# An RWKV and coupled-FFN kernel on eight cores: the prefix's share of the numerator made in the logarithm on GpSimd and ScalarE, and the own value product placed behind the values of tile 3

## The diff under test

- `scan_p_weight` (two scans of 512) and `prefix_share` (one multiplication of 1024) go from VectorE. The share's logarithm is made on GpSimd: token distance times decay (`decay_by_token`, two halves, placed behind the last normalisation), less the running maximum (`less_maximum`), less the cut exponent of `ex[STATE_Y]` (`less_cut`). ScalarE takes its exponential in two halves (the new `prefix_share`), with the initial maximum as the bias.
- On ScalarE the cutting of the exponents of `STATE_Y` is separated from their exponential and moves ahead of the `TOKEN_W` weights; `y_exps` of `STATE_Y` waits for `less_cut`.
- TensorE's own value product moves from between the transposes of tile 2 and the keys of tile 1 to behind the values of tile 3. Its mixed input gets a buffer of its own (`own_v_mix`), its product goes to the PSUM pair C, and the pairs of the values of tiles 4 to 7 change. The copy of its product out of PSUM (`store_own(1)`) moves on ScalarE from behind the first logit to behind the `TOKEN_W` weights.

```diff
         xt_own = sb("xt_own", M, 1 + TN)
         MIXED = 3
         mixed = sb("mixed", MIXED, M, TN)
+        own_v_mix = sb("own_v_mix", M, TN)
         v_high = sb("v_high", NT - SPLIT, M, TN, dt=F32R)
         v_low = sb("v_low", NT - SPLIT, M, TN, dt=F32R)
         w_v_high = sb("w_v_high", M, C, dt=F32R)
...
 
         ex = [flat(xn_stage[:, i, :, :]) for i in range(2)] + [mixed[:, i, :, :] for i in range(2)]
         STATE_W, TOKEN_W, STATE_Y, TOKEN_Y = range(4)
-        O, PN, Q, PW = range(4)
-        scans = [prev_v[:, i, :, :] for i in range(4)]
+        O, PN, Q = range(3)
+        scans = [prev_v[:, i, :, :] for i in range(3)]
         rel, b2v, num = [prev_v[:, 4 + i, :, 0:TN] for i in range(3)]
         bv = kv[:, 0, :, :]
-        p_share = rel
+        p_share = prev_v[:, 3, :, 0:TN]
         den = flat(x_all[:, 1, :, :])
         rec = den
         y = num
...
         s_b2v = sem("b2v_done")
         s_q = sem("q_scanned")
         s_p = sem("p_scanned")
-        s_pw = sem("p_weight_scanned")
+        s_tw = sem("decay_by_token_ready")
+        s_log = sem("p_share_log_steps_done")
+        s_cut = sem("y_exponents_cut")
         s_aq = sem("aq_done")
         s_ap = sem("ap_done")
         s_den = sem("den_done")
...
         def k_pair(n):
             return PAIR_A if n and n % 2 == 0 else PAIR_B
 
-        V_PAIR = {0: PAIR_A, 1: PAIR_C, 2: PAIR_A, 3: PAIR_B, 4: PAIR_C, 5: PAIR_A, 6: PAIR_B, 7: PAIR_A}
+        V_PAIR = {1: PAIR_C, 2: PAIR_A, 3: PAIR_B, 0: PAIR_C, 4: PAIR_A, 5: PAIR_B, 6: PAIR_A, 7: PAIR_B}
         R_PAIR = PAIR_C
         O_PAIR = PAIR_C
 
...
                 pool.wait_ge(s_vhigh, n - SPLIT + 1)
                 G.tensor_tensor(low_v(n), mixed_v(n), high_v(n).bitcast(F32), ALU.subtract).then_inc(s_vlow, 1)
 
+            def decay_by_token():
+                pool.wait_ge(s_dist, 16)
+                pool.wait_ge(s_vmix, M * 4)
+                pool.wait_ge(s_negdecay, 1)
+                for m in range(M):
+                    G.tensor_scalar(p_share[:, m, :], distance, float(TN - 1), decay[:, m:m + 1], ALU.add, ALU.mult
+                                    ).then_inc(s_tw, 1)
+
+            def less_maximum():
+                pool.wait_ge(s_tw, M)
+                pool.wait_ge(s_o, M)
+                G.tensor_tensor(p_share, p_share, scans[O][:, :, 0:TN], ALU.subtract).then_inc(s_log, 1)
+
+            def less_cut():
+                pool.wait_ge(s_log, 1)
+                pool.wait_ge(s_cut, M)
+                G.tensor_tensor(p_share, p_share, ex[STATE_Y], ALU.subtract).then_inc(s_log, 1)
+
             pool.wait_ge(s_vec, 16)
             G.tensor_scalar(one_minus[:, :], vecs[:, K_MIX:K_MIX + 2 * M], -1.0, 1.0, ALU.mult, ALU.add
                             ).then_inc(s_omix, 1)
...
             layer_norm(5)
             layer_norm(6)
             layer_norm(7)
+            decay_by_token()
             pool.wait_ge(s_rscale, M)
             G.tensor_tensor(d_own, d_own, xt_own[:, :, 0:TN], ALU.add).then_inc(s_radd, 1)
             pool.wait_ge(s_wvhigh, 1)
...
                             ).then_inc(s_wvlow, 1)
             for n in range(SPLIT, NT):
                 low_part(n)
+            less_maximum()
+            less_cut()
 
         @block.scalar
         def _(act):
...
                                  ).then_inc(s_relu, 1)
                 act.wait_ge(s_relu, M * (i + 1))
                 S.activation(ex[kind], ex[kind], ACT.Exp, scale=-1.0).then_inc(s_ex, 1)
+
+            def cut_exponents(kind, sign, start):
+                act.wait_ge(s_rel, 1)
+                for m in range(M):
+                    S.activation(ex[kind][:, m, :], rel[:, m, :], ACT.Relu, scale=sign, bias=start[:, m:m + 1]
+                                 ).then_inc(s_cut, 1)
+
+            def y_exps(i, kind):
+                act.wait_ge(s_cut, M * (i + 1))
+                if kind == STATE_Y:
+                    act.wait_ge(s_log, 2)
+                S.activation(ex[kind], ex[kind], ACT.Exp, scale=-1.0).then_inc(s_ex, 1)
+
+            def prefix_share():
+                act.wait_ge(s_log, 2)
+                act.wait_ge(s_init, 1)
+                for m in range(M):
+                    S.activation(p_share[:, m, :], p_share[:, m, :], ACT.Exp, bias=scans[O][:, m, 0:1]
+                                 ).then_inc(s_share, 1)
 
             def global_act(i):
                 act.wait_ge(s_gp, i + 1)
...
             store_shares(2)
             act.wait_ge(s_const, 1)
             tanh_logit(0)
-            store_own(1)
             S.preload_act_table_set(EXP_LN_SET)
             act.wait_ge(s_wv, 16)
             S.copy(w_v_high[:, :, :], w_kvr[:, 1, :, :]).then_inc(s_wvhigh, 1)
...
             scan_weights(0, STATE_W, -1.0, decay_pos)
             act.wait_ge(s_merge, 4)
             S.activation(cand_exp[:, :, :], cand_rel[:, :, :], ACT.Exp).then_inc(s_mexp, 1)
+            cut_exponents(STATE_Y, -1.0, vecs[:, FIRST:FIRST + M])
             scan_weights(1, TOKEN_W, 1.0, decay)
+            store_own(1)
             exponentials(7)
-            scan_weights(2, STATE_Y, -1.0, vecs[:, FIRST:FIRST + M])
-            scan_weights(3, TOKEN_Y, 1.0, neg_first)
+            y_exps(0, STATE_Y)
+            prefix_share()
+            cut_exponents(TOKEN_Y, 1.0, neg_first)
+            y_exps(1, TOKEN_Y)
 
             S.preload_act_table(ACT.Gelu)
             gelu1(1)
...
             def own_mix(w):
                 dve.wait_ge(s_own, 1)
                 for m in range(M):
-                    V.scalar_tensor_tensor(out=mixed[:, ring(0, w), m, :], in0=d_own[:, m, :],
+                    V.scalar_tensor_tensor(out=(mixed[:, ring(0, 0), m, :], own_v_mix[:, m, :])[w], in0=d_own[:, m, :],
                                            scalar=scalar((K_MIX, V_MIX)[w], m), in1=xt_own[:, m, 0:TN],
                                            op0=ALU.mult, op1=ALU.add).then_inc(s_mix0, 1)
 
...
                     dve.wait_ge(s_first, 5)
                 if n == 2:
                     dve.wait_ge(s_kown, M)
-                elif n == 3:
-                    dve.wait_ge(s_vown, M)
                 elif n > 3:
                     dve.wait_ge(s_kp, M * (n - 3))
                 for m in range(M):
...
 
             def prefix_y(m):
                 dve.wait_ge(s_pp, m + 1)
-                dve.wait_ge(s_share, m + 2)
+                dve.wait_ge(s_share, M + m + 1)
                 dve.wait_ge(s_loc, 1)
                 V.scalar_tensor_tensor(out=y[:, m, :], in0=p_share[:, m, :], scalar=p_prefix[:, m:m + 1],
                                        in1=num[:, m, :], op0=ALU.mult, op1=ALU.add).then_inc(s_y, 1)
...
 
             def scan_starts():
                 V.memset(scans[PN][:, :, 0:1], 0.0).then_inc(s_start, 1)
-                V.memset(scans[PW][:, :, 0:1], 1.0).then_inc(s_start, 1)
-
-            def scan_p_weight():
-                dve.wait_ge(s_ex, 1)
-                dve.wait_ge(s_start, 2)
-                for m in range(M):
-                    V.tensor_tensor_scan(scans[PW][:, m, 1:1 + TN], ex[STATE_W][:, m, :],
-                                         scans[PN][:, m, 0:1].to_broadcast([P, TN]), scans[PW][:, m, 0:1],
-                                         ALU.mult, ALU.add).then_inc(s_pw, 1)
 
             def token_values():
                 dve.wait_ge(s_kv, 2 * M)
...
                 V.tensor_tensor(bv, ex[TOKEN_Y], kv[:, 1, :, :], ALU.mult).then_inc(s_bv, 1)
 
             def scan_p():
+                dve.wait_ge(s_start, 1)
                 dve.wait_ge(s_b2v, 1)
                 for m in range(M):
                     V.tensor_tensor_scan(scans[PN][:, m, 1:1 + TN], ex[STATE_W][:, m, :], b2v[:, m, :],
...
                 dve.wait_ge(s_bv, 1)
                 V.tensor_tensor(num, num, bv, ALU.add).then_inc(s_num, 1)
 
-            def prefix_share():
-                dve.wait_ge(s_pw, M)
-                dve.wait_ge(s_relu, 4 * M)
-                V.tensor_tensor(p_share, ex[STATE_Y], scans[PW][:, :, 0:TN], ALU.mult).then_inc(s_share, 1)
-
             def r_over_den():
                 dve.wait_ge(s_rec, 1)
                 dve.wait_ge(s_rt, M)
...
                 dve.wait_ge(s_rr, 1)
                 dve.wait_ge(s_num, 1)
                 V.tensor_tensor(num, num, rec[:, :, :], ALU.mult).then_inc(s_loc, 1)
-                dve.wait_ge(s_share, 1)
+                dve.wait_ge(s_share, M)
                 for m in range(M):
                     V.tensor_tensor(p_share[:, m, :], p_share[:, m, :], rec[:, m, :], ALU.mult).then_inc(s_share, 1)
 
...
             update(0)
             weighted_v(2)
             weighted_v(3)
-            scan_p_weight()
             weighted_v(4, (0,))
             token_values()
             weighted_v(4, (1,))
...
             denominator()
             turn(1)
             update(1)
-            prefix_share()
             local_numerator()
             weighted_v(6, (0,))
             r_over_den()
...
```

(15 more changed lines are left out.)

## The program it belongs to

```python
xn = layernorm(x)
xx = shift_by_one_token(xn)
k = (xn * mix_k + xx * (1 - mix_k)) @ Wk.T
v = (xn * mix_v + xx * (1 - mix_v)) @ Wv.T
r = (xn * mix_r + xx * (1 - mix_r)) @ Wr.T
w, u = -exp(time_decay), time_first
def step((p, q, o), (kt, vt)):                 # over the tokens
    no = maximum(o, u + kt)
    A, B = exp(o - no), exp(u + kt - no)
    y = (A * p + B * vt) / (A * q + B)
    no2 = maximum(w + o, kt)
    A2, B2 = exp(w + o - no2), exp(kt - no2)
    return (A2 * p + B2 * vt, A2 * q + B2, no2), y
s = (sigmoid(r) * scan(step, k, v)) @ Wo.T
g = silu(coupled_ffn(xn))     # 3 cycles of a 4-layer net, gelu between, then a turn
out = x + s * g
```

## Where the time went without the edit

| what | value |
|---|---|
| time, median of 3 runs (lowest to highest) | 112.91 us (112.33 to 124.44) |
| the profiled execution, its own time | 112.67 us |
| its span on the slowest core (all cores) | 110.9 us (108.2 to 110.9) |
| TensorE matmul busy | 99.0 us, 89% |
| VectorE busy | 94.2 us, 85% |
| ScalarE busy | 73.5 us, 66% |
| GpSimd busy | 36.1 us, 33%; nothing after 60.5 us |
| chain that ended last, by engine | VectorE 31%, TensorE 30%, ScalarE 23%, issue 7%, DMA 6% |
| granted TensorE clock of the slowest core | 0.995 |

### Its profile

How to read it: one execution, slowest core, us unless ns; L and a number is a source line. 1 busy time by engine, 2 the same in 40 slices (tenths; PEclk the granted TensorE clock), 3 DMA queues, 4 the chain that set the end, 5 groups by cost and what they waited for, 6 DMA issues and landing times.

```text
span 110.9 us, 1262 instructions; the slowest of 8 cores (108.2 to 110.9 us)
## 1 busy us (share of the span) xinstructions
PE 99.0 (89%) x326; PEld 50.9 (46%) x326; DVE 94.2 (85%) x236; ACT 73.5 (66%) x127; POOL 36.1 (33%) x67
## 2 busy tenths in 40 slices
PE   3986999979999997979999999999999999998800
PEld 3976554343454534346444454444344554643200
DVE  0159899999957999999697999999999489999990
ACT  4104959577756679499979479999922499635620
POOL 3022533989988094935688000000000000000000
PEclk9999999999999999999999999999999999999998
DMA  1979999950000000000000000000000005000013
GB/s 20 187 231 310 323 303 369 334 186 0 6 0 6 0 0 0 0 0 0 0 0 0 3 0 0 6 0 0 0 0 0 0 0 185 4 0 0 0 46 143
DMA packets 3190, 7.38 MB, mean 67 GB/s; under 512 B 480, under 2 KB 752, under 8 KB 3184
## 3 DMA queue, kind: packets, MB, share of 16 engines
q1 hardware_dynamic: 3008, 7.28, 20.8%
q10 hardware_dynamic: 176, 0.04, 0.2%
HBM read 6.79 MB, written 0.52 MB: 66 GB/s over the span
## 4 chain that ended last, share of the span: by engine, by line
DVE 31%; PE 30%; ACT 23%; issue 7%; DMA 6%; SPq 0%; DVEq 0%; ACTq 0%
PE ps L1041 12%; DMA x_all<-x 6%; DVE mixed L703 5%; DVE x_all L706 5%; DVE stats L661 4%; PE ps L1072 4%; PE ps L997 4%; PE ps L1015 3%; DVE weight L730 2%; DVE mixed L687 2%; ACT mixed L529 2%; ACT xn_stage L529 2%; ACT weight L514 2%; DVE xn_stage L675 2%; ACT xn_stage L532 2%
## 5 line engine op out<-in xcount | busy, mean ns | idle before, releaser
L1041 PE MATMUL ps<-mixed,w_kvr 128*128 128x512 f32 x56 | 25.0, 592 | 0.0
L1072 PE MATMUL ps<-x_all,w_kvr 128*128 128x512 f32 x40 | 18.4, 599 | 0.0
L661 DVE BATCH_NORM_STATS2 stats<-x_all 128x6 f32<-128x256 f32 x32 | 11.3, 411 | 6.5 <-DMA x_all<-x 6.5
L1041 PEld LDWEIGHTS ps<-mixed,w_kvr 128*128 128x128 f32 x56 | 10.2, 190 | 11.0 <-issue 10.0
L477 ACT ACTIVATE prev_v<-ps,one_minus 128x512 f32<-128x512 f32 x14 | 9.6, 688 | 6.4 <-PE ps L997 6.3
L412 POOL TENSOR_SCALAR xn_stage<-x_all,neg_mean,rstd 128x256 f32<-128x256 f32 x24 | 13.4, 571 | 1.0 <-issue 1.0
L703 DVE SCALAR_TENSOR_TENSOR mixed<-ps,vecs,weight 128x512 f32<-128x512 f32 x14 | 10.4, 741 | 2.1 <-ACT weight L479 2.1
L997 PE MATMUL ps<-ident,xn_stage 128*128 128x128 f32 x64 | 9.2, 277 | 3.0 <-DVE x_all L706 1.6
L1072 PEld LDWEIGHTS ps<-x_all,w_kvr 128*128 128x128 f32 x40 | 7.4, 190 | 8.2 <-issue 8.1
L997 PEld LDWEIGHTS ps<-ident,xn_stage 128*128 128x128 f32 x64 | 7.1, 141 | 8.2 <-issue 4.9
L722 DVE CUSTOM_DVE_ANT_0 weight<-ps,far 128x512 f32<-128x512 f32 x14 | 9.2, 682 | 1.8 <-PE ps L1041 1.8
(11 more groups left out here) (153 smaller groups left out, 173.0 us busy)
## 6 DMA issues: line engine op xcount, KB each, us to landing
x_all<-x SPq DMA_DIRECT2D x7, 512.0 KB, 11.1
x_all<-x SPq DMA_DIRECT2D x2, 256.0 KB, 5.3
x_all<-x_own_t SPq DMA_DIRECT2D x1, 512.0 KB, 3.4
out<-h SPq DMA_DIRECT2D x2, 256.0 KB, 2.1
w_c<-cn_w_p SPq DMA_DIRECT2D x1, 256.0 KB, 7.9
w_kvr<-wk_p SPq DMA_DIRECT2D x1, 256.0 KB, 8.3
w_kvr<-wv_p SPq DMA_DIRECT2D x1, 256.0 KB, 9.6
r_tanh<-distance_in SPq DMA_DIRECT2D x1, 256.0 KB, 10.6
```

Of the source, the lines that this page charges most:

```text
L661: V.bn_stats(stats[:, n, k, :], raw(n, k)).then_inc(s_stat, 1)
L1041: last = mm(ps[:, k_pair(n) + m, :], w_kvr[:, 0, k, columns], mixed[:, ring(n, 0), k, :], start=(k == 0), stop=(k == M - 1))
L1072: last = mm(bank, w_kvr[:, 1, k, columns], mixed_v(n)[:, k, :], start=(k == 0), stop=(k == M - 1))
```

## Measured

Run time stayed within half a per cent, up by 0.46%.

The changed kernel takes 112.97 us (median of 20 runs) against 112.45 us for the kernel before: ratio 1.0046, 95% interval 1.0029 to 1.0062. It is slower by half a microsecond, clear of noise and far inside 2%.

The account below looks back on a forecast made before the run. The prediction took TensorE and ScalarE before the second layer of cycle 1 as the bound: 0.8 us later there, less 0.2 us from VectorE, about 0.6 us slower, 113.4 us, range 111.6 to 115.0.

Parts of the forecast that it names:

- The early stretch gives 2.3 us, not 3.5: At 24 to 34 us, removing the own value product closes VectorE's three gaps; mix of tile 3 starts about 2.3 us earlier.
- TensorE returns the product whole, about 1.2 us later with 0.2 us of slack: At 60 to 81 us TensorE is full: 3.5 less 2.3, about 1.2 us later at cycle 1's second layer, 0.2 slack.
- ScalarE's table load 0.7 us later: At 60 to 81 us, copies and exponentials 2.6 plus wait 0.4 less 2.3: Gelu table load about 0.7 us later.
- Both engines together put the layer 0.8 us later: At the second layer of cycle 1 (80.81 us before), TensorE and ScalarE together cause some 0.8 us delay.
- VectorE's 3.7 us are worth 0.2 us: In the later chain, VectorE losing two scans and one whole-tile multiplication gains perhaps 0.2 us.
- GpSimd has time for its steps: GpSimd is idle and can take the steps added to it; no size given.
- The other side, 3.5 us carried to the end: Rival: ScalarE not bound to wait, early 3.5 us and VectorE's relief reach the end, about 110.5 us; chance of faster 0.14.

## Looking back

### Why the prediction was right, and where its terms were off

The main cause of the outcome: the own value product, moved behind the values of tile 3, stands in front of the second layer of cycle 1 (the middle one of the coupled net's three cycles), where TensorE has no gap. It brings 3.43 us there (from the product's first matmul to that of the next work), and taking it out of the early stretch gave 2.45 us. Counted from the mix of tile 2, the second layer starts at 56.32 us instead of 55.61 us, and the kernel's last VectorE operation ends 0.50 us later, as the time does (112.97 against 112.45 us). With the product moved and nothing else changed that layer came at the same 56.34 us. The share's new exponentials fill ScalarE up to nearly the same moment but did not set it: with them left out of the changed kernel the layer did not move (56.36 us). With the product left out it came 1.14 us earlier; with product and exponentials left out, 2.36 us earlier, and the whole kernel took 110.70 us, 0.9858 of the kernel before.

- **The early stretch gives 2.3 us, not 3.5.** Right. The keys of tile 1 came 3.54 us earlier, but the mix of tile 3 followed that of tile 2 by 6.36 us instead of 8.81 us, so 2.45 us. VectorE's three waits (0.31, 0.90 and 1.11 us) were nearly all there was to take.
- **TensorE returns the product whole, about 1.2 us later with 0.2 us of slack.** Right in kind and slightly too large. The prediction took the product at 3.5 us, and gave its two halves as 1.88 us each; their lines in the kernel before read 1.88 and 1.98 us. Where it was moved it cost 3.43 us. 3.43 less 2.45 is 0.98 us, and 0.71 us arrived, so 0.27 us was slack.
- **ScalarE's table load 0.7 us later, from 2.6 us of copies and exponentials and a wait of 0.4 us.** The sum is near (0.60 us measured), two of its terms were not. The wait for the product was 0.91 us, the two copies took 1.06 us together (71.30 to 73.27 us less the wait) instead of 1.3; the exponentials took 1.22 us. The remaining 0.13 us is about what the new order of the cutting saves: the two cuts of `STATE_Y` took 1.35 us up to their exponential right behind them (73.45 to 74.80 us in the kernel before), and take 1.23 us up to the next work now (67.76 to 68.99 us). 1.22 + 1.06 + 0.91 - 2.45 - 0.13 = 0.61 us.
- **Both engines together put the layer 0.8 us later.** 0.71 us at its start, but 0.61 us at the turn of cycle 1 that follows from it: the layer's four matmuls take 1.98 us by their line in the kernel before, where their first weights are loaded only as the layer starts (80.80 and 80.81 us), and 1.88 us in the changed kernel, where the load starts 0.13 us ahead. TensorE is the later of the two engines: with the share's exponentials left out the table load came 1.19 us earlier and the layer not at all. ScalarE is close behind: with the product left out it decided, and TensorE idled 1.62 us for it.
- **VectorE's 3.7 us are worth 0.2 us.** Small, as was said, and smaller still: 0.11 us. From the turn of cycle 1 to the end it took 19.31 us before and takes 19.20 us now; with the product moved alone and VectorE's scans kept it was 19.30 us, with the share made the new way alone 19.21 us. The place is the last turn. In the kernel before VectorE was still at the second half of `prefix_y` (L790) when ScalarE's factor was ready, and started the turn 0.16 us behind it; in the changed kernel VectorE waits and starts 0.03 us behind it:

```profile
101.80 0.81 ACT L508 ACTIVATE factor<-tanh_l,alpha,beta 128x512 f32<-128x512 f32 x1
...
102.10 0.76 DVE L790 SCALAR_TENSOR_TENSOR prev_v<-prev_v,p_prefix 128x512 f32<-128x512 f32 x1
...
102.77 1.22 DVE L743 TENSOR_TENSOR turned<-factor,x_all 128x1024 f32<-128x1024 f32 x1
```

```profile
102.92 0.81 ACT L532 ACTIVATE factor<-tanh_l,alpha,beta 128x512 f32<-128x512 f32 x1
...
103.76 1.23 DVE L787 TENSOR_TENSOR turned<-factor,x_all 128x1024 f32<-128x1024 f32 x1 [0.48 <-ACT factor L532]
```

- **GpSimd has time for its steps.** It had: in the changed kernel the logarithm was ready at 71.2 us, and ScalarE came to it at 74.7 us. The first of its two subtractions did slow a neighbour (last section), off the path.
- **The other side, 3.5 us carried to the end.** Nothing of it: with the product moved alone the kernel took 1.0094 of the time before, with the share made the new way alone 1.0117.

The sum was 0.8 less 0.2 for 0.6 us slower; measured to the turn and from it, it is 0.61 less 0.11 for 0.50 us. Both terms were too large, and their errors partly cancelled, which is luck. The forecast of 113.4 us also stands on the first three runs of the kernel before, with a median of 112.91 us; over 20 runs that kernel takes 112.45 us, and the same sum gives about 113.05 us, against 112.97 us measured.

What the prediction did not see is how the parts combine: alone they cost 1.17% and 0.94%, together 0.46%. On ScalarE the moved cutting of `STATE_Y` fills part of the time in which it would wait for the product (2.0 us of waits with the product moved alone, 0.91 us in the changed kernel), so the exponentials fit in behind TensorE's 56.32 us.

### What to carry to other kernels

Where two engines meet at one point of the chain almost level, price a move by both queues up to that point and take the larger; relief of one alone, here 1.2 us of exponentials, can be worth nothing until the other is relieved too. Work moved from a stretch where another engine has gaps to one where its own engine is full gives back only the gaps (2.45 us here) and costs its whole length (3.43 us). Relief of an engine is worth what it does at the waits that end last, not its share of the total: 3.7 us off VectorE bought 0.11 us. Whether the new exponentials or the product would cost less in some third place was not tried.

### What the runs showed of the hardware

An idle time marked before a weight load need not be idle time of TensorE's matmuls. In the changed kernel the load for the second layer is marked as waiting for ScalarE, while the matmul row has no gap, and 1.2 us less on ScalarE (the exponentials left out) moved nothing. The timeline of the changed kernel, weight loads (L1099 is the matmul work before, L1142 the second layer):

```profile
81.17 0.19 PEld L1099 LDWEIGHTS ps<-x_all,w_kvr 128*128 128x128 f32 x1 [0.24 <-issue]
81.90 0.32 PEld L1142 LDWEIGHTS ps<-h,w_crest 128*128 128x128 f32 x2 [0.54 <-ACT h L511]
```

With the exponentials left out the same load runs 0.43 us ahead of its matmul:

```profile
80.95 0.19 PEld L1141 LDWEIGHTS ps<-h,w_crest 128*128 128x128 f32 x1 [0.24 <-issue]
...
81.38 1.88 PE L1141 MATMUL ps<-h,w_crest 128*128 128x512 f32 x4
```

In the changed kernel the load starts only 0.13 us ahead (81.90 against 82.03 us), 0.3 us later than that, at no cost. With the product moved alone it starts together with the layer, and the four matmuls take 1.98 us instead of 1.88 us:

```profile
81.31 0.30 PEld L1112 LDWEIGHTS ps<-h,w_crest 128*128 128x128 f32 x2 [0.69 <-ACT h L488]
81.31 1.98 PE L1112 MATMUL ps<-h,w_crest 128*128 128x512 f32 x4
```

The Trainium skill, "TensorE: Matmul & The Clock Gate", says in the table of specifications at its head that the engine's queue pulls weight loads ahead of matmuls in flight. The rows agree: a load runs up to 0.43 us ahead of its matmul, beside the one before it.

GpSimd's two subtractions of the same size took 2.98 and 1.99 us, and during the longer one a VectorE operation on one column took 0.74 us, ending as GpSimd did, where it took 0.15 us in the kernel before. It took 0.15 us with the product moved alone too, where GpSimd has no subtraction there, and 0.73 to 0.74 us in each of the kernels with the share's logarithm on GpSimd. The changed kernel's timeline:

```profile
61.82 1.23 DVE L845 TENSOR_TENSOR prev_v<-prev_v,kv 128x1024 f32<-128x1024 f32 x1
...
61.93 2.98 POOL L433 TENSOR_TENSOR prev_v<-prev_v 128x1024 f32<-128x1024 f32 x1 [3.39 <-DVE prev_v L840]
...
64.18 0.74 DVE L956 TENSOR_TENSOR alpha<-range_sign,g_tanh 128x1 f32<-128x1 f32 x1
...
69.22 1.99 POOL L438 TENSOR_TENSOR prev_v<-prev_v,mixed 128x1024 f32<-128x1024 f32 x1 [4.32 <-ACT mixed L561]
```

The Trainium skill, "GPSIMD Engine Reference", Specifications, says that the engine shares its SBUF interfaces with VectorE and contends with VectorE instructions that have two SBUF inputs; the stretched operation is of that kind, and the operations between, which read one input from PSUM, kept their 0.68 us. One row shows that such an operation is not always the one to lose: the subtraction of 128x1024 that VectorE had begun 0.11 us before GpSimd (L845, two SBUF inputs) kept the 1.23 us of the kernel before, and here it is GpSimd that took 1.0 us longer than in its second subtraction, during which VectorE read PSUM. That the one which starts first keeps its time, and the other waits, fits these rows; no run changed their order, so it is a reading and not shown.
